# A two-layer mixture-of-experts kernel: sums and bias rows by accumulating transfers of GpSimd, spread on ScalarE, new orders on every engine

## The chip, the cores and the metric

The kernel runs on one core of a Trainium2 chip. A core has TensorE (PE in the profile; its weight loads are PEld), VectorE (DVE), ScalarE (ACT) and GpSimd (POOL), which compute, and SyncE (SP), which here only issues transfers. The metric is the device time of one launch in microseconds, the median of several runs.

## The reference

The input is 16 blocks of 256 tokens with 128 features, in float32. Cut to what matters:

```python
xn = layernorm(x)                                  # layer 0
f  = xn @ W.T + b
s  = softmax(f @ f.T + 0.01 * clip(|i - j|, 0, 10)) @ f
sh = (silu(xn @ gate.T) * (xn @ up.T)) @ down.T    # shared FFN
p  = sigmoid(xn @ router.T + routing_bias); top 2 of 8, shares w
m  = sum over the two experts of w_e * ((silu(xn @ g_e) * (xn @ u_e)) @ d_e)
x  = x + s * silu(sh + m)
xn = layernorm(x)                                  # layer 1
w  = xn @ Wqkv.T, 16 heads of 8
Pi = softmax over heads of temp * sum((w / |w| over tokens)^2)
attn = 1 / (1 + dots),  dots = sum over tokens of Pi_norm * w * w
s  = (-(w * Pi) * attn) @ Wout.T + bout
e  = argmax over 8 of an MLP on the block's last token
g  = silu(xn + 0.3 * ((gelu(xn @ W1[e] + b1[e]) @ W2[e] + b2[e]) @ Wo + bo))
x  = x + s * g
```

## The kernel before

Tokens lie in 32 tiles of 128 partitions. Two tiles are a block; four tiles (two blocks) are a chunk, c = 0 to 7. Each engine has its program written out by hand as a list of calls; a call is a step of a chunk, a block b or an expert unit u, and begins with waits on semaphores of the other engines. The order of the lists is thus the order of the work, and an engine that waits holds up all that stands behind it in its list. Transfers are issued by SP and, where rows are scattered, by GpSimd.

Layer 0. After the layernorm (XA), TensorE makes features, the gate and up products of the shared FFN and its down product, which lands in SH. VectorE ranks the tokens by expert; GpSimd then scatters each tile's rows, once for each of a token's two experts, to a scratch in DRAM (disp, L2412, 64 transfers). The scratch is read back as 71 units of 128 rows of one expert (fetch on SP). For each unit VectorE copies the expert's weights (choose_w, L1329), TensorE multiplies (gate_up, L580, down_e, L588), ScalarE scales the result by its share (L1968), and GpSimd scatters it to a second scratch, yc (scat, L2435), at a slot for each token: slot 0 for the first expert, slot 1 for the second. Units are ordered so that the chunks 0 to 2, 3 to 5, 6 and 7 become complete one after the other. collect(c) on SP brings both slots of a chunk back; VectorE adds the slots (add_results, L1363), adds SH (add_shared, L1368), and ScalarE takes silu (gated); gate_s multiplies by the attention's output and gate_x adds X (L1378).

Layer 1. Per chunk: statistics and norm1 (L1100) give xn in XA; turn1, proj, squares, heads, center, soft and share (L1438) lead to Pi. expand (L2421) writes Pi eight times side by side to XT, so that TensorE can spread it over the features. dots sums, attention(c) gives 1 / (1 + dots) (L1466 to L1471), attn_out (L1460) multiplies w by the spread Pi. weigh_out (L2018) on ScalarE makes a copy of Wout scaled by a block's attention, with a factor for each feature, and out1 multiplies by it on TensorE.

For the expert, select writes the index of the largest probability to SELI, in sets of 6, 6 and 4 blocks. expert1(b) on SP reads the index and loads that expert's W1 with its fused second matrix (WS, L312) and the bias row broadcast over the partitions (BB, L313). GpSimd adds BB to xn (add_bias, L2430). ff_up and a gelu (L2028), ff_out on TensorE and VectorE, a silu (gate1, L2038), end_s, end_x and the store follow. The fused matrices (W2 times Wo, the bias row through Wo) are made once by fuse and fuse_b on TensorE and stored to DRAM by SP.

Of the kernel before, what the change touches and what calls it, by code (L numbers as in the profile page):

```python
# [11 lines left out]
ALU = mybir.AluOpType  # L12
# [58 lines left out]
def program(nc, D, out):  # L71
    with ExitStack() as ctx:
# [3 lines left out]
        def sem(name):  # L76
# [64 lines left out]
        YC = xb_flat[:, 0:3072].rearrange("p (t s d) -> p t s d", s=2, d=128)  # L141
# [6 lines left out]
        BB = EP[:, 2, 512:1024].rearrange("p (c b i d) -> p c b i d", c=2, b=2, i=1)  # L148
# [3 lines left out]
        WOB = EP[:, 1, :].rearrange("p (b d) -> p b d", d=128)  # L152
# [16 lines left out]
        d_bb = [sem(f"d_bb{i}") for i in range(2)]  # L169
# [23 lines left out]
        s_selx, s_soft, s_px, s_wob, s_h1, s_g1 = (sem(n) for n in (  # L193
            "sel_exp", "soft", "pi_spread", "wout_weighted", "h1", "end_silu"))
# [23 lines left out]
        def results(c, s):  # L218
            return YC[:, 4 * (c % 3):4 * (c % 3) + 4, s, :]
# [23 lines left out]
        def _(e):  # L243
# [26 lines left out]
            def fetch(u):  # L270
# [10 lines left out]
                if j == 0:  # L281
                    row[g] = table(mybir.EngineType.SP, 1, u, ROWS - 128)
                e.dma_start(XS[:, g % 4, j, :], xs[bass.ds(row[g][j], 128), :]).then_inc(d_xs[g % 4], 16)

            def collect(c):
# [5 lines left out]
                if c >= 3:  # L291
                    e.wait_ge(s_ya, c - 2)
                e.dma_start(YC[:, 4 * (c % 3):4 * (c % 3) + 4, :, :].rearrange("p (b t) s d -> p b (t s d)", b=2),
                            yc.rearrange("(c b p q) d -> c p b (q d)", c=NC, b=2, q=4)[c]).then_inc(d_yt[c], 16)

            def expert1(b):
# [4 lines left out]
                if b == 0:  # L301
                    e.wait_ge(d_w1, 16)
                    e.wait_ge(d_fz, 64)
                    e.wait_ge(d_fb, 16)
# [8 lines left out]
                e.dma_start(BB[:, b // 2 % 2, b % 2, 0, :], bf[bass.ds(v, 1), :].broadcast_to([128, 128])).then_inc(d_bb[b // 2 % 2], 16)  # L313
# [47 lines left out]
            fetch(16)  # L361
            fetch(17)
# [8 lines left out]
            store_b()  # L371
# [2247 lines left out]
```

## Time and profile before

| | us |
|---|---|
| median of 3 runs (lowest to highest) | 378.95 (377.59 to 382.49) |
| profiled execution: its own time | 376.74 |
| its span | 374.9 |
| TensorE, weight loads | 283.9 (76%), 243.4 (65%) |
| VectorE | 221.6 (59%) |
| ScalarE | 191.6 (51%) |
| GpSimd | 156.2 (42%) |

The granted TensorE clock was 0.901 of full speed on the mean. Busy times are sums over the whole span; the span falls into stretches whose limits differ, so they are read stretch by stretch. For orientation: layer 0 up to the shared FFN reaches to about 135 us, with GpSimd's scatters in 27 to 62 and 84 to 135; attention and the first experts follow to 206; the experts go on to about 317; layer 1 begins beside them and runs alone to the end.

### The profile page before, as it was taken

Reading aid. Unit: us, or ns where it says so; the run is one execution under the profiler, and the core shown is the slowest. Engines: PE = TensorE matmul, PEld = TensorE weight load, DVE = VectorE, ACT = ScalarE, POOL = GpSimd, SP = SyncE. Lnnn points to the kernel's source line nnn. Section 1 sums busy time; section 2 is a strip of 40 time slices with the busy share of each in tenths; the row PEclk is TensorE's granted clock in tenths of the full one; section 3 lists DMA queues with packets and bytes.
Section 4 is the critical chain, followed back from the end, with each engine's and each line's share of the span. In section 5 each row is a group of like instructions: output and inputs, shape, how many; then the busy total and the mean of one; then the engine's idle time right before and its main releaser. Section 6 shows DMA issues by size and latency. Waiting matters only on the chain.

```text
span 374.9 us, 6870 instructions
## 1 busy us (share of the span) xinstructions
PE 283.9 (76%) x1982; PEld 243.4 (65%) x1982; DVE 221.6 (59%) x828; ACT 191.6 (51%) x443; POOL 156.2 (42%) x175
## 2 busy tenths in 40 slices
PE   7999103996630039999397898889987998898994
PEld 5667003763520039899396888889877985786993
DVE  5988201695111035865341544469728898999997
ACT  3877002441100044657233544356758988898983
POOL 2107772007777600003546346546752546443130
PEclk9999855999666559999879899999998999999998
DMA  7981110001122213000213422362227126562352
GB/s 226 347 306 46 55 50 21 2 2 50 52 62 73 64 50 79 3 0 25 62 52 95 160 74 71 96 210 79 79 85 224 53 73 155 184 152 63 85 197 86
DMA packets 31221, 36.03 MB, mean 96 GB/s; under 512 B 4792, under 2 KB 24386, under 8 KB 30928
## 3 DMA queue, kind: packets, MB, share of 16 engines
q1 hardware_dynamic: 26864, 27.13, 24.5%
q0 software_dynamic: 4320, 8.47, 6.7%
q8 instruction: 17, 0.28, 0.3%
q14 instruction: 20, 0.16, 0.1%
HBM read 22.97 MB, written 14.12 MB: 99 GB/s over the span
## 4 chain that ended last, share of the span: by engine, by line
PE 49%; another core or an unknown queue 23%; DVE 14%; ACT 5%; issue 5%; DMA 2%; SPq 0%; DVEq 0%; POOL 0%; ACTq 0%; POOLq 0%
PE PS L580 13%; PE PS L588 6%; PE PS L551 4%; PE PS L510 3%; PE PS L532 3%; PE PS L516 3%; PE PS L524 2%; PE PS L484 2%; PE PS L566 2%; PE PS L461 2%; DVE XA L1100 2%; DMA XS<-xs_scratch 1%; PE PS L609 1%; PE PS L688 1%
## 5 line engine op out<-in xcount | busy, mean ns | idle before, releaser
L2435 POOL DMA_INDIRECT yc_scratch<-YS,XS x71 | 73.2, 1031 | 107.8 <-ACT YS L1968 89.8
L580 PE MATMUL PS<-XG,XT 128*128 128x128 f32 x568 | 76.1, 284 | 7.5 <-DVE HHE L1317 4.3
L580 PEld LDWEIGHTS PS<-XG,XT 128*128 128x128 f32 x568 | 70.5, 199 | 10.1 <-issue 7.7
L1317 DVE TENSOR_TENSOR HHE<-EP,PS 128x256 f32<-128x256 f32 x71 | 28.7, 415 | 44.9 <-ACT EP L1961 28.6
L2412 POOL DMA_INDIRECT xs_scratch<-XA,POS x32 | 31.3, 979 | 48.3 <-DVE POS L1222 25.6
L588 PE MATMUL PS<-WE,HHE 128*128 x284 | 44.0, 291 | 6.8 <-DVE HHE L1317 5.3
L1961 ACT ACTIVATE EP<-PS 128x256 f32<-128x256 f32 x71 | 26.5, 388 | 37.0 <-PE PS L580 21.6
L588 PEld LDWEIGHTS PS<-WE,HHE 128*128 128x128 f32 x284 | 38.7, 203 | 9.4 <-issue 8.8
L551 PE MATMUL PS<-F,EP 128*128 128x129 f32 x128 | 17.8, 286 | 24.4 <-ACT EP L1937 24.4
L1968 ACT ACTIVATE YS<-PS,XS 128x128 f32<-128x128 f32 x71 | 25.4, 370 | 20.4 <-remote 10.0
L2412 POOL DMA_INDIRECT xs_scratch<-XB,POS x32 | 31.1, 972 | 9.7 <-issue 9.7
L1329 DVE COPY XT<-WE 128x512 f32 x71 | 29.9, 444 | 7.9 <-PE PS L580 5.7
L551 PEld LDWEIGHTS PS<-F,EP 128*128 128x128 f32 x128 | 16.5, 200 | 25.4 <-ACT EP L1937 25.0
L1306 DVE TENSOR_TENSOR EP<-EP,PS 128x512 f32<-128x512 f32 x16 | 10.9, 683 | 29.9 <-remote 21.3
L484 PE MATMUL PS<-WA,XT 128*128 128x137 f32 x64 | 10.6, 303 | 21.0 <-ACT XT L1907 21.0
L484 PEld LDWEIGHTS PS<-WA,XT 128*128 128x128 f32 x64 | 9.8, 209 | 25.3 <-ACT XT L1907 22.4
L532 PE MATMUL PS<-FT 128*128 128x256 f32 x64 | 19.5, 440 | 5.0 <-issue 5.0
L1119 DVE TENSOR_TENSOR F<-PS,WA 128x274 f32<-128x274 f32 x16 | 6.9, 439 | 26.2 <-remote 23.4
L1937 ACT ACT_TABLE_LOAD x1 | 1.3, 1283 | 39.7 <-remote 39.7
L1928 ACT ACTIVATE SH<-PS 128x512 f32<-128x512 f32 x8 | 4.7, 592 | 31.3 <-remote 28.2
L1100 DVE TENSOR_SCALAR XA<-X,MV,RS 128x128 f32<-128x128 f32 x64 | 19.3, 374 | 0.6
L510 PE MATMUL PS<-XT,WB 128*128 128x512 f32 x32 | 16.4, 604 | 3.6 <-issue 2.9
(222 smaller groups left out, 603.0 us busy)
## 6 DMA issues: line engine op xcount, KB each, us to landing
XS<-xs_scratch SPq DMA_DIRECT2D x71, 65.0 KB
XB<-yc_scratch SPq DMA_DIRECT2D x8, 512.0 KB, 4.5
WE<-in_we SPq DMA_DIRECT2D x1, 3072.0 KB, 14.0
X<-in_x SPq DMA_DIRECT2D x8, 256.0 KB, 5.2
out<-X SPq DMA_DIRECT2D x8, 256.0 KB, 2.5
S<-wf_scratch SPq DMA_DIRECT2D x7, 257.0 KB
XB<-wf_scratch SPq DMA_DIRECT2D x6, 257.0 KB, 4.3
yc_scratch<-YS,XS POOLq DMA_INDIRECT x71
```

The source lines that it names most:

```text
L484: m = e.matmul(PS[k][:, i * 137:(i + 1) * 137], tile(XT, 2 * b + i), WA[:, 0:137], start=True, stop=True)
L510: e.matmul(PS[k][:, :], WB[:, f * 128:(f + 1) * 128], tile(XT, 4 * c, 4), start=True, stop=True).then_inc(p_g, 1)
L532: m = e.matmul(PS[k][:, i * 256:(i + 1) * 256], tile(FT, 2 * b + i), tile(FT, 2 * b, 2), start=True, stop=True)
L551: m = e.matmul(PS[k][:, i * 129:(i + 1) * 129], PT[:, kb, j, i * 128:(i + 1) * 128], F[:, 2 * b + j, 0:129], start=j == 0, stop=j == 1)
L580: m = e.matmul(PS[k][:, f * 128:(f + 1) * 128], WC[:, u % 4, f * 128:(f + 1) * 128], XG[:, g % 2, j * 128:(j + 1) * 128], start=True, stop ...
L588: m = e.matmul(PS[k][:, 0:128], HHE[:, u % 3, f * 128:(f + 1) * 128], WE[:, bass.ds(reg[u // 4][u % 4] + (512 + f * 128), 128)], start=f = ...
L1100: m = e.tensor_scalar(XA[:, t, 0:128], X[:, t, :], MV[:, t, 0:1], RS[:, t:t + 1], ALU.subtract, ALU.mult)
L1317: e.tensor_tensor(HHE[:, u % 3, :], SGE[:, u % 3, :], PS[k][:, 256:512], ALU.mult).then_inc(s_hhe, 1)
L1329: e.tensor_copy(WC[:, u % 4, :], WE[:, bass.ds(reg[u // 4][u % 4], 512)]).then_inc(s_wc, 1)
L1961: e.activation(SGE[:, u % 3, :], PS[k][:, 0:256], ACT.Silu, bias=0.0, scale=1.0).then_inc(s_sge, 1)
L2412: e.indirect_dma_start(out=xs, out_offset=bass.IndirectOffsetOnAxis(ap=POS[:, s, t:t + 1], axis=0), in_=T[:, t, :], in_offset=None, bounds ...
L2435: e.indirect_dma_start(out=yc, out_offset=bass.IndirectOffsetOnAxis(ap=XS[:, g % 4, j, 128:129].bitcast(U32), axis=0), in_=YS[:, u % 8, :] ...
```

## The change

1. **add_first(c)**: GpSimd issues a transfer that adds slot 0 of the chunk's results onto SH where it lies. yc has all of slot 0 first, then all of slot 1. collect(c) brings only slot 1; add_results adds SH and slot 1; add_shared is gone.
2. **add_bias(b)**: GpSimd reads the expert's index into a register and issues a transfer that adds the bias row onto xn in XA. SP's second transfer in expert1 and VectorE's wait for GpSimd's sum go; ff_out waits for the transfers (d_bb).
3. **expand** is done by ScalarE instead of GpSimd.
4. **weigh_out** is gone: attn_out takes the attention as a factor for each partition and waits for it; out1 multiplies by Wout itself.
5. Registers with the units' rows are loaded eight at a time instead of four.
6. down_e(0) on ScalarE waits for the filling of the scratch.
7. The lists of all five engines have new orders.

```diff
+            def rows_of(c, s):
+                return yc.rearrange("(s c b p i) d -> s c p b (i d)", s=2, c=NC, b=2, i=2)[s, c]
...
             def collect(c):
...
-                e.dma_start(YC[:, 4 * (c % 3):4 * (c % 3) + 4, :, :].rearrange("p (b t) s d -> p b (t s d)", b=2),
-                            yc.rearrange("(c b p q) d -> c p b (q d)", c=NC, b=2, q=4)[c]).then_inc(d_yt[c], 16)
+                e.dma_start(slot1(c).rearrange("p (b i) d -> p b (i d)", b=2), rows_of(c, 1)).then_inc(d_yt[c], 16)
...
             def expert1(b):
...
-                if b >= 4:
-                    e.wait_ge(s_xnb, b // 2 - 1)
...
-                e.dma_start(BB[:, b // 2 % 2, b % 2, 0, :], bf[bass.ds(v, 1), :].broadcast_to([128, 128])).then_inc(d_bb[b // 2 % 2], 16)
...
             def out1(c, k, free=None, n=0):
-                e.wait_ge(s_wob, c + 1)
...
-                    m = e.matmul(PS[k][:, i * 128:(i + 1) * 128], tile(WT, 4 * c + i), WOB[:, (2 * c + i // 2) % 8, :],
+                    m = e.matmul(PS[k][:, i * 128:(i + 1) * 128], tile(WT, 4 * c + i), d_("wout"),
...
             def add_results(c):
...
-                e.tensor_tensor(four(F, c), results(c, 0), results(c, 1), ALU.add).then_inc(s_ya, 1)
-
-            def add_shared(c):
-                e.wait_ge(s_sh, c + 1)
-                e.wait_ge(s_ya, c + 1)
-                e.tensor_tensor(four(F, c), four(F, c), four(SH, c), ALU.add).then_inc(s_acc, 1)
+                e.wait_ge(d_sum[c], 16)
+                e.tensor_tensor(four(F, c), four(SH, c), slot1(c), ALU.add).then_inc(s_ya, 1)
...
             def attn_out(b, k):
...
-                e.tensor_tensor(w, pi(k), w, ALU.mult).then_inc(s_ot, 1)
+                e.wait_ge(s_attn, b // 2 + 1)
+                e.scalar_tensor_tensor(out=w, in0=pi(k), scalar=ATT[:, b:b + 1], in1=w, op0=ALU.mult, op1=ALU.mult).then_inc(s_ot, 1)
...
             def ff_out(c, k):
...
-                e.wait_ge(s_xnb, c + 1)
+                e.wait_ge(d_bb[c], 32)
...
-            def weigh_out(c):
...
-                    m = e.activation(WOB[:, b % 8, :], d_("wout"), ACT.Copy, bias=0.0, scale=ATT[:, b:b + 1])
+            def expand(c):
+                e.wait_ge(s_pi, c + 1)
+                if c >= 2:
+                    e.wait_ge(p_sp, 2 * c - 2)
+                for h in range(2):
+                    m = e.activation(PXP[c % 2][:, h, :].rearrange("p (i h d) -> p i h d", i=2, d=8),
+                                     bc(LG[:, c, 2 * h:2 * h + 2, :], [128, 2, 16, 8]), ACT.Copy, bias=0.0, scale=1.0)
+                m.then_inc(s_px, 1)
...
+            def add_bias(b):
+                c, g = b // 2, set_of(b // 2)
+                i = b - 2 * SETS[g]
+                if i == 0:
+                    e.wait_ge(s_chosen, g + 1)
+                if b == 0:
+                    e.wait_ge(d_fb, 16)
+                e.wait_ge(p_x1, c + 1)
+                v = nc.values_load(SELI[i:i + 1, g, 0:1], engines=(mybir.EngineType.Pool,), min_val=0, max_val=7,
...
+                e.dma_start(XA[:, 2 * b:2 * b + 2, 0:128], bf[bass.ds(v, 1), :].unsqueeze(1).broadcast_to([128, 2, 128]),
+                            accum_op=ALU.add).then_inc(d_bb[c], 16)
...
+            def add_first(c):
+                if c in SETS:
+                    last = DONES[set_of(c)]
+                    for u in range(last - 8, last):
+                        e.wait_ge(d_y[u % 8], 16 * (u // 8 + 1))
+                e.wait_ge(s_sh, c + 1)
+                e.dma_start(SH[:, 4 * c:4 * c + 4, :].rearrange("p (b i) d -> p b (i d)", b=2), rows_of(c, 0),
+                            accum_op=ALU.add).then_inc(d_sum[c], 16)
```

The first place is GpSimd after the last scatters of the experts' results. Before, expansions (XT<-C) and bias additions (XA<-XA,EP) stand there:

```order
L2435 DMA yc_scratch<-YS,XS 8192x128 [waits ys] x2
L2421 COPY XT<-C 128x256 [waits pe_spread,pi]
L2421 COPY XT<-C 128x256
L2430 ISA
L2430 TENSOR_TENSOR XA<-XA,EP 128x4x128 [waits d_bb0,pe_xt1]
L2430 TENSOR_TENSOR XA<-XA,EP 128x4x128 [waits d_bb1,pe_xt1]
L2421 COPY XT<-C 128x256 [waits pe_spread,pi]
L2421 COPY XT<-C 128x256
```

In the changed kernel the same place reads (SH<-yc_scratch is add_first, XA<-bf_scratch add_bias, TENSOR_LOAD the read of the index):

```order
L2421 DMA yc_scratch<-YS,XS 8192x128 [waits ys] x3
L2413 TENSOR_LOAD SELI [waits pe_xt1]
L2415 ISA
L2415 DMA XA<-bf_scratch 128x2x128
L2432 DMA SH<-yc_scratch 128x2x256 [waits d_y4,d_y3,d_y5,d_y2,d_y6,d_y1,shared_out,d_y0,d_y7]
L2432 DMA SH<-yc_scratch 128x2x256 [waits shared_out]
L2413 TENSOR_LOAD SELI [waits pe_xt1]
L2415 ISA
L2415 DMA XA<-bf_scratch 128x2x128
L2413 TENSOR_LOAD SELI [waits pe_xt1]
L2415 ISA
```

No computing is left there; transfers follow one another, the sums of chunks 6 and 7 behind the bias of block 3, and further biases behind them. The sums of chunks 0 to 5 stand among the scatters of the experts' results, the last of them before scat(58).

The second place is VectorE around its last step of the last expert, HHE<-EP,PS (hidden(70)). Before, three norm1 steps (a RECIPROCAL and four TENSOR_SCALAR) follow it, of which the first two are shown:

```order
L1317 TENSOR_TENSOR HHE<-EP,PS 128x256 [waits pe_y,silu_expert] x2
L1097 RECIPROCAL RS<-RS 128x4 [waits deviation1]
L1100 TENSOR_SCALAR XA<-X,MV,RS 128x128 [waits vector_steps]
L1100 TENSOR_SCALAR XA<-X,MV,RS 128x128 x3
L1097 RECIPROCAL RS<-RS 128x4 [waits d_fused,deviation1]
L1100 TENSOR_SCALAR XA<-X,MV,RS 128x128 [waits vector_steps]
```

Now they stand ahead of it, with a share behind:

```order
L1094 RECIPROCAL RS<-RS 128x4 [waits deviation1]
L1097 TENSOR_SCALAR XA<-X,MV,RS 128x128 [waits vector_steps]
L1097 TENSOR_SCALAR XA<-X,MV,RS 128x128 x3
L1094 RECIPROCAL RS<-RS 128x4 [waits d_fused,deviation1]
L1097 TENSOR_SCALAR XA<-X,MV,RS 128x128 [waits vector_steps]
L1097 TENSOR_SCALAR XA<-X,MV,RS 128x128 x3
...
L1094 RECIPROCAL RS<-RS 128x4 [waits d_fused,deviation1]
L1097 TENSOR_SCALAR XA<-X,MV,RS 128x128 [waits vector_steps]
L1097 TENSOR_SCALAR XA<-X,MV,RS 128x128 x3
L1314 TENSOR_TENSOR HHE<-EP,PS 128x256 [waits pe_y,silu_expert]
```

The three norm1 steps, one center and the sums of one block (L1438, L1444, in the part left out) moved ahead of it. On TensorE a turn1, a proj and two spreads moved ahead of the last expert in the same way.

The third place is the end of ScalarE's list. Before, two scalings of Wout (EP<-WD,SM) stand between the gelu of the last block and the last silu:

```order
L2038 ACT_TABLE_LOAD
L2038 ACTIVATE F<-F 128x4x128 [waits ffn_out]
L2018 ACTIVATE EP<-WD,SM 128x128 [waits pe_out1,attention]
L2018 ACTIVATE EP<-WD,SM 128x128
L2018 ACTIVATE EP<-WD,SM 128x128 [waits pe_out1,attention]
L2018 ACTIVATE EP<-WD,SM 128x128
```

Now the last expansion (XT<-C), the gelu steps and the silu steps alternate, with the table loads between them:

```order
L2006 ACTIVATE XT<-C 128x256 [waits pe_spread,pi]
L2006 ACTIVATE XT<-C 128x256
L2027 ACT_TABLE_LOAD
L2027 ACTIVATE F<-F 128x4x128 [waits ffn_out] x3
L2017 ACT_TABLE_LOAD [waits pe_ff_out]
L2017 ACTIVATE EP<-PS,XB 128x256 [waits pe_ff_up]
L2017 ACTIVATE EP<-PS,XB 128x256
L2017 ACTIVATE XT<-PS,S 128x256 [waits pe_ff_out,pe_ff_up]
L2017 ACTIVATE XT<-PS,S 128x256
```

Of ACT_TABLE_LOAD, 12 stand behind ScalarE's last scaling of an expert's result before, 13 now; over the whole list there are 35 in both.

## Rows read from the trace of the kernel before

**Rows 1.** The page, first part: busy us (share of the span) and instructions by engine.

```profile
PE 283.9 (76%) x1982; PEld 243.4 (65%) x1982; DVE 221.6 (59%) x828; ACT 191.6 (51%) x443; POOL 156.2 (42%) x175
```

**Rows 2.** Stretches: length, busy us (instructions) by engine, PE clock, DMA share, GB/s.

```profile
27.00:62.00 35.00, 11.68 (x68) 8.15 (x66) 11.41 (x52) 8.54 (x15) 23.58 (x24) 0.76 0.14 46
174.00:206.00 32.00, 23.84 (x181) 22.80 (x179) 10.81 (x33) 10.17 (x32) 18.57 (x19) 0.89 0.24 67
275.00:311.00 36.00, 31.73 (x256) 29.24 (x256) 27.16 (x103) 28.95 (x69) 16.25 (x16) 0.95 0.37 115
311.00:375.00 64.00, 55.58 (x408) 45.52 (x406) 57.49 (x238) 52.90 (x126) 21.12 (x29) 0.98 0.45 130
```

**Rows 3.** Waits of ScalarE, 27 to 62, then 174 to 206: us, times, longest.

```profile
ACT SH L1928 <- remote: 20.6, 1, 20.6
...
ACT YS L1968 <- remote: 10.0, 2, 8.9
```

**Rows 4.** The page's costliest groups (busy, mean ns, idle before): a scatter to the scratch.

```profile
L2412 POOL DMA_INDIRECT xs_scratch<-XB,POS x32 | 31.1, 972 | 9.7 <-issue 9.7
```

**Rows 5.** Groups of VectorE lines, 311 to 375 us: busy, mean ns, idle before.

```profile
L1460 DVE TENSOR_TENSOR FT<-PS,FT 128x256 f32<-128x256 f32 x16 | 6.6, 413 | 0.0
...
L1100 DVE TENSOR_SCALAR XA<-X,MV,RS 128x128 f32<-128x128 f32 x16 | 5.7, 430 | 0.1
...
L1466 DVE SCALAR_TENSOR_TENSOR SM<-SM 128x2 f32<-128x2 f32 x8 | 2.7, 343 | 0.0
L1438 DVE TENSOR_TENSOR C<-C,WA 128x64 f32<-128x64 f32 x8 | 2.4, 301 | 0.3
...
L1378 DVE TENSOR_TENSOR X<-X,F 128x512 f32<-128x512 f32 x2 | 2.3, 1170 | 0.0
...
L1368 DVE TENSOR_TENSOR F<-F,SH 128x512 f32<-128x512 f32 x2 | 1.3, 674 | 0.0
```

**Rows 6.** Groups of GpSimd lines, the same stretch.

```profile
L2430 POOL TENSOR_TENSOR XA<-XA,EP 128x512 f32<-128x512 f32 x8 | 11.3, 1423 | 6.2 <-DMA EP<-bf_scratch 6.1
L2421 POOL COPY XT<-C 128x256 f32<-128x256 f32 x16 | 5.9, 398 | 25.6 <-DVE C L1438 25.1 <-ACT YS L1968 0.4
```

**Rows 7.** Single lines: ns min/median/max, first and last start us.

```profile
L1466 DVE SCALAR_TENSOR_TENSOR SM<-SM x8: 139/153/1021, 321.8 to 367.0; 128x2 f32<-128x2 f32 x8
...
L1378 DVE TENSOR_TENSOR X<-X,F x8: 652/679/1667, 256.7 to 332.3; 128x512 f32<-128x512 f32 x8
...
L1438 DVE TENSOR_TENSOR C<-C,WA x8: 224/225/833, 312.5 to 361.4; 128x64 f32<-128x64 f32 x8
...
L1100 DVE TENSOR_SCALAR XA<-X,MV,RS x32: 329/343/1237, 263.7 to 340.5; 128x128 f32<-128x128 f32 x32
...
L2435 POOL DMA_INDIRECT yc_scratch<-YS,XS x71: 964/972/1684, 173.9 to 316.9; - x71
```

**Rows 8.** Timeline of GpSimd (start, us): a bias addition.

```profile
327.56 2.83 POOL L2430 TENSOR_TENSOR XA<-XA,EP 128x512 f32<-128x512 f32 x1 [4.28 <-DMA EP<-bf_scratch]
```

**Rows 9.** Groups of ScalarE lines, 311 to 375 us.

```profile
L2018 ACT ACTIVATE EP<-WD,SM 128x128 f32<-128x128 f32 x16 | 5.5, 391 | 1.1 <-DVE SM L1471 1.1
L2028 ACT ACT_TABLE_LOAD x4 | 5.1, 1283 | 0.1
...
L2028 ACT ACTIVATE XT<-PS,S 128x256 f32<-128x256 f32 x10 | 4.2, 483 | 0.0
...
L1987 ACT ACTIVATE F<-PS 128x256 f32<-128x256 f32 x10 | 3.8, 396 | 0.3 <-PE PS L609 0.3
```

**Rows 10.** Timeline of SP, transfers as issued (start, us).

```profile
351.04 0.33 SPq L312 DMA_DIRECT2D WB<-wf_scratch  x1
351.56 0.34 SPq L313 DMA_DIRECT2D EP<-bf_scratch  x1
...
355.71 0.82 SPq L312 DMA_DIRECT2D S<-wf_scratch  x1
```

**Rows 11.** Timeline of VectorE: add_results of chunks 6 and 7.

```profile
326.86 1.27 DVE L1363 TENSOR_TENSOR F<-XB 128x512 f32<-128x512 f32 x2
```

More of the change, by code:

```diff
@@ new lines, in _ @@
+            ff_up(6, 5, s_ot, 6)
+            proj(5, 4)
+            ff_up(7, 3, s_h1, 5)
+            ff_out(4, 0)
+            ff_out(5, 0)
+            ff_out(6, 5)
+            turn_h(4, 3, s_h1, 8)
+            ff_out(7, 5)
+            heads(5, 7)
+            spread(6, 4, s_w, 6)
+            spread(7, 2)
+            turn1(6, 0)
+            ff_up(8, 1)
+            ff_up(9, 7, s_ht, 6)
+            turn_h(5, 3)
+            turn1(7, 0, s_xt1, 7)
+            proj(6, 6)
+            ff_up(10, 3, s_ctr, 6)
@@ new lines, in _ @@
+            choose1(2, 4, s_ot, 7)
+            proj(7, 0)
+            choose2(2, 4)
+            spread(8, 2, s_ot, 8)
+            spread(9, 1)
+            heads(6, 7, s_h1, 10)
+            ff_out(8, 5)
+            ff_out(9, 5)
+            turn_h(6, 7)
+            out1(0, 3, s_h1, 11)
+            heads(7, 2, s_ot, 9)
+            ff_out(10, 1, s_ot, 10)
+            turn_h(7, 2)
+            out1(1, 4)
+            spread(10, 6)
+            spread(11, 0)
+            ff_up(11, 2, s_ctr, 8)
@@ L1814, in _ @@
+            sel_logits(1, 1)
+            ff_out(0, 7)
+            select(1)
+            dots(5, 5)
+            weigh(4)
             add_results(6)
             add_results(7)
-            add_shared(6)
-            add_shared(7)
-            ff_out(0, 0)
-            ff_out(1, 2)
+            attention(2)
             gate_s(6)
+            attn_out(4, 0)
+            attn_out(5, 5)
+            share(3)
+            ff_out(1, 1)
+            gate_x(6)
+            stats1(6)
             gate_s(7)
-            gate_x(6)
@@ L1861, in _ @@
+            dots(10, 6)
+            dots(11, 0)
+            end_s(0, 3)
+            end_s(1, 4)
+            attention(5)
+            end_s(2, 5)
+            attn_out(10, 6)
+            end_x(0)
             end_x(1)
-            center(7, 7)
             end_x(2)
+            dots(12, 3)
+            dots(13, 5)
+            attn_out(11, 0)
+            ff_out(5, 1)
+            attention(6)
+            dots(14, 4)
+            attn_out(12, 3)
+            end_s(3, 2)
+            end_s(4, 7)
@@ new lines, in _ @@
+            turn1(0, 7)
+            gate(60, 4)
+            turn1(1, 0)
+            down_e(58, 5)
+            turn_x(16, 6)
+            squares(0, 2)
+            turn1(2, 1)
+            keep(0, 2)
+            squares(1, 5)
+            gate(61, 4)
+            gated(3)
+            keep(1, 5)
+            gate(62, 7)
+            gate(63, 1)
+            down_e(59, 0)
+            heads(0, 3)
+            gated(4)
+            down_e(60, 4)
+            down_e(61, 5)
+            gate(64, 2)
```

1845 lines of the change are left out of this document (879 added, 966 removed).

## The prediction, made before the changed kernel was run

> **What bounds the kernel now.** I read the page's busy line first [rows 1]: TensorE works 283.9 of 374.9 us, VectorE 221.6, ScalarE 191.6, GpSimd 156.2. No engine is full over the whole span, so the averages decide nothing; the work by stretch does [rows 2]. Four kinds of stretch are to be seen in it. In 27 to 62 us (a second one like it is 84 to 135) GpSimd issues scatters of rows to the scratch back to back, and TensorE works only 11.68 of 35 us. In 174 to 206 us GpSimd is busy 58% of the time and TensorE 23.84 of 32. In 275 to 311, the end of layer 0's experts, TensorE works 31.73 of 36 and is the bound, VectorE 27.16. From 311 to the end layer 1 runs: VectorE 57.49, TensorE 55.58, ScalarE 52.90 of 64 us, all nearly full, VectorE most.
>
> Next the waits of ScalarE [rows 3]. In the GpSimd runs it waits 20.6 us at one instruction, and 8.9 us at another in 174 to 206, for a "remote" releaser, though the TensorE work it needs had ended by the records. I read this as: while GpSimd issues transfers without a pause, the news that a matmul is done arrives late. One such transfer takes 972 ns, with 9.7/32 = 0.30 us before it [rows 4]. That is the main danger of a change that gives GpSimd more of them.
>
> **The sum.** It is made against the profiled execution's own 376.74 us (span 374.9, 1.84 around it); the median of the three runs, 378.95, is 2.21 above, and I carry the difference over to it.
>
> 1. add_shared goes. Its eight VectorE additions took 0.67 us each; by the order six ran beside the experts, where TensorE is the bound, and are worth nothing now; two stood in the tail [rows 5]: 2 x 0.674 = **-1.35**.
>
> 2. GpSimd stops computing (16 expansions of 398 ns, 8 bias additions of 1423 ns [rows 6]). In the tail some VectorE lines are longer than their own medians: L1466 343 against 153 ns (8 times, 1.52 us), L1378 1170 against 679 (2, 0.98), L1438 301 against 225 (8, 0.61), L1100 430 against 343 (16, 1.39) [rows 5, 7]. Together 4.50 us. The stretched ones coincide with GpSimd's own computing: a bias addition starts at 327.56 and lasts 2.83 us against a mean of 1.42 [rows 6, 8]. VectorE is 0.9 busy there, so I count 0.9 of it: **-4.0** (ends 0 and -4.5).
>
> 3. Steps move ahead of the last expert. By the order VectorE does the three norm1 steps of chunks 3 to 5 before the last hidden instead of after: 12 rows of L1100, at their median of 343 ns (what lies above it is in term 2) 4.1 us [rows 7]. The stretch that receives them has 36 - 27.16 = 8.8 us free on VectorE but 4.3 free on TensorE [rows 2], and TensorE's steps that hang on them (a turn1, a proj, two spreads) come forward too. The cover is thus half there: **-2.1** (ends 0 and -4.1).
>
> 4. ScalarE takes the 16 expansions and loses the 16 weighings of 391 ns, 6.3 us. A ScalarE operation of 128x256 took 396 ns, the dearest operation of that shape 483 [rows 9]: 16 x 396 = 6.3, so the trade is even (0 to +1.5). By the order one table load more, 1283 ns [rows 9], falls behind the last expert. ScalarE has 11 us free of 64, so I count half: **+0.6**.
>
> 5. attn_out keeps its form, 128x256 from PSUM with a factor per row added: the plain form took 413 ns [rows 5], 0. It now waits for VectorE's own attention of its chunk; in the new order that stands ahead of it, so the price is order, not time. What waits behind it is out1 on TensorE, which no longer waits for ScalarE.
>
> 6. SP issues one transfer a block in place of two. Before, a block's weights and its bias row go out 0.52 us apart (351.04, 351.56), and the weights of the set's fourth block at 355.71 [rows 10]; with half the issues that is 3 x 0.52 earlier, some 2 us with the waits between. TensorE's hidden layer of the set waits for those weights, but VectorE has work meanwhile, so 0 (end -2). Collecting one slot instead of two halves 512 KB; add_results of the last chunks came at 326.86 [rows 11], ten us after the last scatter at 316.9 [rows 7], so that is covered as well. If GpSimd's accumulates are late, this is the place that is late next. The register loads by eight instead of by four lie beside other work: 0.
>
> 7. GpSimd issues 24 new transfers: 8 first results to SH, 16 bias rows to XA. How long one takes is not in the trace. The nearest row is a scatter of 128 rows, 0.97 [rows 4]; an accumulate has 256 pieces, so the other end is twice that, 1.94. I take the near end. Six of the first kind and three of the second stand among the scatters of the experts. There GpSimd goes from 16.25 of 36 busy to some 21 (five more at 0.97; 58%), the share of 174 to 206, where TensorE was idle 25% against 12% in 275 to 311 [rows 2]; 13% of some 12 us around the new transfers gives **+1.5** (ends 0 and the rival below).
>
> 8. The front, 0 to 135 us, has new orders on all engines, but GpSimd's runs of scatters set its length (24 of them in 27 to 62 [rows 2]) and keep their order: 0. For bounds I take 3 us either way, an eighth of the 23 us that TensorE stands idle in that run: what an earlier or later release of the runs could shift.
>
> Sum: -1.35 - 4.0 - 2.1 + 0.6 + 1.5 = -5.35. That is 371.4 for the profiled execution and **373.6** for the median, 1.4% less than now.
>
> **The rivals.**
>
> *All of it arrives.* Terms 1 to 3 come whole (-1.35 - 4.5 - 4.1 = -9.95), the GpSimd transfers and the table load hide, and SP's 2 us and up to 3 in front may come on top: -10 to -15, a median of 364 to 369, say 366.5. For it: VectorE is relieved where it is the fullest, and the chains of the bias and of out1 lose a hand-over each. Against it: TensorE's own work is unchanged, and it is 87% busy there. Chance 0.26.
>
> *Slower: GpSimd's runs come back in the tail.* By the order its last 14 accumulates stand back to back in groups of 4 (two sums, two biases), 6 (biases of set 1) and 4 (of set 2), with a register load between. The first run at 27 us shows what that does: TensorE at 11.68 of 35, 0.33, against 0.87 in the tail [rows 2], a loss of 0.62 of the time. With d for one accumulate and 0.3 between, as among the scatters [rows 4], the price is 14 x (d + 0.3) x 0.62. At d = 0.97 it is +11.0, and with the other terms (-6.85) the time is 383.1, no measurable change; at d = 1.94 it is +19.4, 391.5. It is slower by over 2% from d = 1.36. Taking d = 1.8: +18.2 - 6.85, so 390. For it: rows 3. Against it: in 275 to 311 GpSimd issues for 45% of the time, and TensorE still works 88% [rows 2]; and VectorE and ScalarE have queued work in the tail. Chance 0.21, of it 0.19 beyond 2%.
>
> *No change.* The holes beside the experts are taken up by GpSimd's new transfers (term 3 is 0, term 7 doubles to +3), ScalarE's longer share (+1.5) and the new table load (+1.3) count whole: -1.35 - 4.0 + 3 + 2.8 = +0.45, 379.4. Chance 0.08.
>
> *Late biases.* Scatters mostly take 972 ns, at most 1684 [rows 7]. If every accumulate in the busy tail took the latter, the last four would end 4 x 0.71 = 2.8 us later than I assume, and ff_out with them: 373.6 + 2.8 = 376.4. The Trainium skill, SBUF — State Buffer, section "SBUF: two separate sides", speaks for it: a transfer that GpSimd issues cannot get its descriptors written while VectorE holds the port pair both share, in fp32 copies from SBUF to SBUF above all. The trace bears it out weakly: the scatters run beside such copies, and their median stays at 972 ns. Chance 0.05.
>
> **Numbers.** The forecast has 0.40 (370 to 376.5, of it 0.08 below 371.4). 2%, about what a measurement of this kernel can tell from no change, is 371.4 to 386.5. Faster: 0.08 + 0.26 = 0.34. Slower: 0.19. Within: 0.47. The range of 8 in 10 reaches from 364, the far end of the first rival, to 386, short of the second's 390; the forecast's own is 370 to 376.5.
>
> **What would show it.** After the change L1466's line, L1100's and L1438's should have tail means near their medians (term 2), and GpSimd no compute at all. An accumulate's own duration decides between 0.97 and 1.94. TensorE should keep 85% or more from the last scatter to the end; at 60% or less, with ScalarE waiting on "remote", the slower rival holds. ScalarE's expansions should be 0.40 to 0.48 us. The prediction fails if the front moves by more than 3 us, which no term of mine would explain, or if add_results comes last, waiting for the sums in SH.

## The result

The changed kernel took 384.53 us, the median of 10 runs (382.97 to 387.74), beside 378.75 us of the kernel before (10 runs, 375.6 to 382.67). The ratio is 1.019, with an interval of 1.0142 to 1.0238. In a second comparison (a_again below) it was 1.0095 (1.0052 to 1.0138). So the kernel is slower, by some 1 to 2%. The prediction was 373.6, faster; the median lies at the far end of its range of 364 to 386, on the other side of no change.

The profiled execution took 384.98 us, its span is 383.3. The page's busy line and two of its rows of transfers (KB of each, median us from issue to landing; SH<-yc_scratch is add_first, XA<-bf_scratch add_bias):

```profile
PE 288.7 (75%) x1982; PEld 246.7 (64%) x1982; DVE 214.6 (56%) x820; ACT 191.8 (50%) x443; POOL 168.6 (44%) x175
...
SH<-yc_scratch POOLq DMA_DIRECT2D x8, 256.0 KB, 9.0
...
XA<-bf_scratch POOLq DMA_DIRECT2D x16, 128.0 KB, 8.0
```

TensorE, VectorE and ScalarE do about the work of before [rows 1], VectorE 7 us less. What is new is the last column: an accumulating transfer of 256 KB lands 9.0 us after its issue, one of 128 KB 8.0 us. The stretches of [rows 2], the last one to the new end:

```profile
27.00:62.00 35.00, 14.77 (x75) 10.23 (x73) 11.70 (x50) 6.30 (x10) 23.67 (x24) 0.80 0.14 47
174.00:206.00 32.00, 25.53 (x184) 24.01 (x183) 11.16 (x34) 10.24 (x32) 18.63 (x19) 0.84 0.33 100
275.00:311.00 36.00, 30.89 (x252) 27.40 (x252) 26.32 (x104) 27.79 (x73) 19.84 (x19) 1.00 0.43 106
311.00:384.00 73.00, 61.44 (x438) 50.53 (x436) 59.54 (x254) 59.79 (x137) 28.26 (x24) 0.96 0.60 132
```

The front is as it was; 27 to 62 us differs by what the new orders put there. In 275 to 311 TensorE works 30.89 us in place of 31.73. The last stretch is 9 us longer, with 61.44 of 73 us on TensorE (84%, before 87%), while the transfers' engines are busy 0.60 of the time against 0.45.

The scatters of the experts' results (ns, first and last start) place the loss:

```profile
L2421 POOL DMA_INDIRECT yc_scratch<-YS,XS x71: 965/972/1394, 173.8 to 321.7; - x71
```

They begin at 173.8 (173.9 before [rows 7]), and the last starts at 321.7 in place of 316.9: 4.8 us are lost beside the experts. Most of them lie among the last seven scatters (timeline of GpSimd, the first and the last of the seven before, then after with the last bias issue among them):

```profile
307.04 0.97 POOL L2435 DMA_INDIRECT yc_scratch<-YS,XS  x1 [2.64 <-ACT YS L1968]
316.92 0.98 POOL L2435 DMA_INDIRECT yc_scratch<-YS,XS  x1 [0.30 <-issue]
```

```profile
308.43 1.07 POOL L2421 DMA_INDIRECT yc_scratch<-YS,XS  x1 [0.30 <-issue]
317.30 1.39 POOL L2415 DMA_DIRECT2D XA<-bf_scratch  x1
321.71 0.97 POOL L2421 DMA_INDIRECT yc_scratch<-YS,XS  x1 [0.30 <-issue]
```

From the first to the last of them 13.3 us pass in place of 9.9. Two things stand in that time: GpSimd issues three bias rows, 1.3 to 1.4 us each, and VectorE comes late to the last step of the experts (input on ScalarE, last of the norm1 steps, last step):

```profile
316.64 0.38 ACT L1947 ACTIVATE EP<-PS 128x256 f32<-128x256 f32 x1
```

```profile
318.15 1.12 DVE L1097 TENSOR_SCALAR XA<-X,MV,RS 128x128 f32<-128x128 f32 x4
319.18 0.42 DVE L1314 TENSOR_TENSOR HHE<-EP,PS 128x256 f32<-128x256 f32 x1
```

The input is ready at 317.02, the step starts at 319.18, behind the norm1 steps that were moved ahead of it. Which of the two would cost how much alone was not run. Neither comes from the bytes that the transfers move: in a_thin and a_both_small (below), whose transfers move hardly any, the seven scatters take 13.3 and 13.8 us too. The granted clock in 206 to 275 us was 0.93 of full speed in this execution against 0.98 before; in a_again it was 0.98, and the last scatter starts at 319.5.

From the last scatter to the end 61.6 us pass in place of 58.0, 3.6 us more (61.5 in a_again):

```profile
316.90:374.90 58.00, 49.78 (x364) 42.00 (x363) 52.16 (x208) 47.34 (x107) 16.59 (x21) 0.98 0.42 124
321.70:383.30 61.60, 51.87 (x370) 42.99 (x368) 49.55 (x206) 49.21 (x109) 19.38 (x16) 0.96 0.58 128
```

The instructions are nearly as many as before (VectorE 206 and 208, TensorE 370 and 364), so no work was moved out of this part. The three norm1 steps had run ahead of the last scatter before as well:

```profile
308.04 0.74 DVE L1317 TENSOR_TENSOR HHE<-EP,PS 128x256 f32<-128x256 f32 x2
309.33 1.11 DVE L1100 TENSOR_SCALAR XA<-X,MV,RS 128x128 f32<-128x128 f32 x4
```

The chain of waits (start, us, what ran or was waited for) shows what the last part waits for:

```profile
321.71 2.34 DMA yc_scratch<-YS,XS
...
324.72 0.69 POOL SH L2432
325.48 9.54 DMA SH<-yc_scratch
335.14 0.69 DVE F L1361
...
360.35 5.99 DMA XB<-wf_scratch
366.39 1.13 PE PS L663 x4
```

The sum of chunk 6 or 7 is issued after the last scatter has landed, and takes 9.54 us to land; add_results stands behind it. Later the weights of the last set, a plain load by SP, take 5.99 us; two such loads took 4.4 at this place before. On VectorE (timeline, with the idle time before and its releaser) add_results waits, and all of VectorE's list behind it:

```profile
333.88 0.69 DVE L1361 TENSOR_TENSOR F<-SH,XB 128x512 f32<-128x512 f32 x1 [2.40 <-DMA SH<-yc_scratch]
335.14 0.69 DVE L1361 TENSOR_TENSOR F<-SH,XB 128x512 f32<-128x512 f32 x1 [0.57 <-DMA SH<-yc_scratch]
```

Before, add_results of these chunks started at 326.86 with no wait [rows 11], ten us after the last scatter; now it starts at 333.88, twelve after it.

### The profile page after: what moved, and what is told of

Same layout as the page of the kernel before. It is cut to its first block, busy times and chain, and to the rows that moved or that the text cites. A ratio compares the mean times of both kernels' runs of the same rounds, so it can differ in the third digit from the quotient of the medians.

```text
span 383.3 us, 6818 instructions
## 1 busy us (share of the span) xinstructions
PE 288.7 (75%) x1982; PEld 246.7 (64%) x1982; DVE 214.6 (56%) x820; ACT 191.8 (50%) x443; POOL 168.6 (44%) x175
## 3 DMA queue, kind: packets, MB, share of 16 engines
q0 software_dynamic: 10848, 12.66, 15.1%
## 4 chain that ended last, share of the span: by engine, by line
PE 45%; another core or an unknown queue 23%; DVE 8%; issue 8%; DMA 7%; ACT 4%; POOL 3%; DVEq 1%; POOLq 0%; SPq 0%; ACTq 0%
PE PS L578 11%; PE PS L586 5%; DMA SH<-yc_scratch 4%; PE PS L548 4%; PE PS L529 3%; PE PS L507 3%; PE PS L513 2%; PE PS L674 2%; PE PS L663 2%; PE PS L521 2%; PE PS L481 2%; POOL yc_scratch L2421 2%; PE PS L458 2%; DMA XB<-wf_scratch 2%
## 5 line engine op out<-in xcount | busy, mean ns | idle before, releaser
L2421 POOL DMA_INDIRECT yc_scratch<-YS,XS x71 | 72.2, 1017 | 101.6 <-ACT YS L1956 81.0
L578 PE MATMUL PS<-XG,XT 128*128 128x128 f32 x568 | 78.3, 289 | 9.5 <-ACT XG L1938 3.9
L578 PEld LDWEIGHTS PS<-XG,XT 128*128 128x128 f32 x568 | 72.7, 203 | 11.9 <-issue 7.1
L586 PE MATMUL PS<-WE,HHE 128*128 x284 | 45.8, 294 | 7.9 <-DVE HHE L1314 5.6
L2415 POOL DMA_DIRECT2D XA<-bf_scratch x16 | 20.7, 1620 | 23.5 <-DVE SELI L1423 22.3
L481 PE MATMUL PS<-WA,XT 128*128 128x137 f32 x64 | 11.1, 315 | 21.9 <-issue 14.2
L1097 DVE TENSOR_SCALAR XA<-X,MV,RS 128x128 f32<-128x128 f32 x64 | 18.4, 364 | 0.6
L1893 ACT ACTIVATE XT<-PS 128x512 f32<-128x512 f32 x8 | 4.7, 590 | 27.9 <-remote 25.9
L529 PE MATMUL PS<-FT 128*128 128x256 f32 x64 | 17.7, 414 | 0.0
## 6 DMA issues: line engine op xcount, KB each, us to landing
WE<-in_we SPq DMA_DIRECT2D x1, 3072.0 KB, 13.8
```

What stands on the lines that cost most here:

```text
L481: m = e.matmul(PS[k][:, i * 137:(i + 1) * 137], tile(XT, 2 * b + i), WA[:, 0:137], start=True, stop=True)
L529: m = e.matmul(PS[k][:, i * 256:(i + 1) * 256], tile(FT, 2 * b + i), tile(FT, 2 * b, 2), start=True, stop=True)
L578: m = e.matmul(PS[k][:, f * 128:(f + 1) * 128], WC[:, u % 4, f * 128:(f + 1) * 128], XG[:, g % 2, j * 128:(j + 1) * 128], start=True, stop ...
L586: m = e.matmul(PS[k][:, 0:128], HHE[:, u % 3, f * 128:(f + 1) * 128], WE[:, bass.ds(reg[u // 8][u % 8] + (512 + f * 128), 128)], start=f = ...
L2415: e.dma_start(XA[:, 2 * b:2 * b + 2, 0:128], bf[bass.ds(v, 1), :].unsqueeze(1).broadcast_to([128, 2, 128]), accum_op=ALU.add).then_inc(d_b ...
L2421: e.indirect_dma_start(out=yc, out_offset=bass.IndirectOffsetOnAxis(ap=XS[:, g % 4, j, 128:129].bitcast(U32), axis=0), in_=YS[:, u % 8, :] ...
```

## The experiments

Each kernel was compared with the kernel before on the same chip; a ratio is to that one. "After" is the changed kernel. A single profiled execution varies by 2 or 3 us from one to the next, so the size of an effect is taken from ratios, and the traces tell only where waits stand.

**What it is about the transfers.** Theory A: they land late and fill the DMA engines. Theory B: GpSimd's issuing holds up the others. Theory C: the new orders are slow by themselves.

a_plain drops `accum_op=ALU.add` from both transfers:

```diff
-                            accum_op=ALU.add).then_inc(d_bb[c], 16)
+                            ).then_inc(d_bb[c], 16)
```

> The changed kernel with its 24 GpSimd transfers as plain writes of the same bytes (they overwrite SH and xn in place of adding, so the sums are not made). Theory A (the accumulating transfers read and write their target, fill the DMA engines, and land 8 to 9 us after issue, so that add_results, the bias of ff_out and the loads of the experts' weights come late): a plain write lands in about 4 us in place of 8 to 9, and the kernel goes to 378 to 381 from 384.5. Theory B (GpSimd's issuing itself delays TensorE's news, whatever is transferred): the issue takes the same 1.4 to 1.6 us, and the time stays at 383 to 386. Theory C (the new orders are slow by themselves): 383 to 386 too, with landings that are short.

Measured: 0.9958 (0.9921 to 0.9994). The loss is gone without the adding. This run alone does not tell A from B, though: the plain transfers land earlier, but GpSimd's issue is shorter too (the last section has both). Nor does it bear out all of theory A. Its last stretch has the transfers' engines as busy as the changed kernel's (0.61 of the time, against 0.60), and a load of expert weights into S took 5.9 us at the median (4.5 in a_again); its row of 311 us to the end:

```profile
311.00:379.30 68.30, 58.52 (x408) 48.47 (x408) 56.34 (x241) 56.39 (x129) 15.93 (x21) 0.96 0.61 136
```

From its last scatter to the end 60.9 us pass, nearly as many as in the changed kernel. So what it gained, it gained ahead of that, and busy DMA engines alone do not make the loss.

a_bias_small, a_first_small and a_both_small cut one or both to a single partition:

```diff
-                e.dma_start(XA[:, 2 * b:2 * b + 2, 0:128], bf[bass.ds(v, 1), :].unsqueeze(1).broadcast_to([128, 2, 128]),
+                e.dma_start(XA[0:1, 2 * b:2 * b + 2, 0:128], bf[bass.ds(v, 1), :].unsqueeze(1).broadcast_to([1, 2, 128]),
...
-                e.dma_start(SH[:, 4 * c:4 * c + 4, :].rearrange("p (b i) d -> p b (i d)", b=2), rows_of(c, 0),
+                e.dma_start(SH[0:1, 4 * c:4 * c + 4, :].rearrange("p (b i) d -> p b (i d)", b=2), rows_of(c, 0)[0:1],
```

> The changed kernel with each of the 16 bias transfers cut to one partition of 128 (the bias of the other tokens is left out). Theory A: the 16 bias transfers are most of the traffic in the last 60 us (2 MB), so add_results of chunks 6 and 7 and the weights of the last set come some 3 us earlier each; 377 to 380. Theory C: 383 to 386.

> The changed kernel with each of the 8 transfers of first results cut to one partition of 128 (the first expert's results of the other tokens are left out). Theory A: add_results of chunks 6 and 7 no longer wait 9 us behind their transfers, and the ones of chunks 1 to 5 come at once; 379 to 382. Theory C: 383 to 386.

> The changed kernel with all 24 accumulating transfers cut to one partition of 128 (bias and first results of the other tokens are left out). Theory A: what the orders and the relieved engines are worth without the transfers' cost; 371 to 375, near the forecast of 373.6. Theory C: 382 or more.

Measured: 0.9974 (0.9931 to 1.0017), 1.0134 (1.0072 to 1.0196), 0.9850 (0.9823 to 0.9878). With the transfers all but gone the same orders are 1.5% faster than before: theory C falls as the explanation of the whole. The bias transfers matter most: on this one chip they cost 2.8% with the sums cut (a_first_small against a_both_small), the sums 1.2% with the bias cut (a_bias_small against a_both_small). With the bias transfers there, cutting the sums gains nothing that can be told, and a_first_small came out where theory C had put it, not where theory A had; the trace of a_first_small shows what still waits (waits of TensorE from the last scatter to the last set's choice: us in total, times, longest):

```profile
PE PS L663 <- DMA XB<-wf_scratch: 4.0, 1, 4.0
PE PS L663 <- DMA S<-wf_scratch: 1.3, 1, 1.3
```

TensorE's hidden layer waits 4.0 and 1.3 us for expert weights, plain loads by SP that share the DMA engines with the bias. With both cut, no such wait is left.

a_thin keeps the number of pieces and cuts each to 8 bytes; a_again is the changed kernel once more, for comparison on the same chip:

```diff
-XA[:, 2 * b:2 * b + 2, 0:128], bf[bass.ds(v, 1), :].unsqueeze(1).broadcast_to([128, 2, 128])
+XA[:, 2 * b:2 * b + 2, 0:2], bf[bass.ds(v, 1), 0:2].unsqueeze(1).broadcast_to([128, 2, 2])
...
-rearrange("p (b i) d -> p b (i d)", b=2), rows_of(c, 0),
+rearrange("p (b i) d -> p b (i d)", b=2)[:, :, 0:2], rows_of(c, 0)[:, :, 0:2],
```

> The changed kernel with the same 24 accumulating transfers in the same 256 pieces each, but 8 bytes a piece in place of 512 or 1024 (most of the bias and of the first results is left out). Theory A (bytes that are read, added and written fill the DMA engines): close to the kernel whose transfers were cut to one partition, 0.98 to 0.99 of before. Theory B (the 256 pieces: GpSimd takes 1.4 to 1.6 us to issue them, and each piece is a packet of its own whatever its size): 1.01 to 1.02, as the change itself, with issue times unchanged.

> The changed kernel once more, on the chip of the next three kernels, as what they are compared with: 1.014 to 1.024 of the kernel before, as measured first.

Measured: a_again 1.0095, below what I expected of it, and a_thin 0.9971 (0.9928 to 1.0014): 1.2% less than the changed kernel on the same chip. GpSimd's issuing is the same in the two (groups of GpSimd, busy and mean ns; after first, beside which a_again has 1608 and 1407 ns, then a_thin):

```profile
L2415 POOL DMA_DIRECT2D XA<-bf_scratch x16 | 20.7, 1620 | 23.5 <-DVE SELI L1423 22.3 <-issue 1.2
L2432 POOL DMA_DIRECT2D SH<-yc_scratch x8 | 10.5, 1408 | 2.0 <-issue 1.3 <-DMA yc_scratch<-YS,XS 0.7
```

```profile
L2415 POOL DMA_DIRECT2D XA<-bf_scratch x16 | 20.7, 1713 | 19.8 <-DVE SELI L1423 18.6 <-issue 1.2
L2432 POOL DMA_DIRECT2D SH<-yc_scratch x8 | 10.5, 1406 | 2.0 <-issue 2.0
```

The same issue times, 1.4 and 1.6 to 1.7 us, and yet no loss against before: the issue is not what cost, and theory B falls as the main cause. What went with the bytes is the DMA engines' share of the last stretch, 0.43 against 0.60 in a_again, 2 to 3 us of each landing, and 3.7 us of the part behind the last scatter, 57.8 against 61.5. a_thin lies between what the two theories expected, and still above a_both_small (0.985, on another chip), so the 256 pieces may have a price too. In a_thin a transfer of 2 KB still took 5.9 to 6.2 us to land, in a_both_small about 3; but GpSimd's issue is shorter there as well (0.83 and 1.04 us), so what of that price is the issue is not shown.

**One part of the change alone, in the kernel before.** b_bias_dma takes over add_bias(b) as it stands in the change, at the places of the eight additions. b_first_dma takes over add_first, the new layout and add_results, behind the same scatters as in the change.

> The kernel before with one part of the change alone: the 16 bias rows added by GpSimd's accumulating transfers, at the places of the eight additions; all else, orders included, as before. Without the additions at all the kernel took 0.9935. If the transfers' traffic and late landing are the cause: 1.005 to 1.02, some 4 to 10 us above that. If their cost comes only with the new orders: 0.99 to 1.0.

> The kernel before with another part alone: the eight chunks' first results added to SH by GpSimd's accumulating transfers (behind the same scatters as in the change, those of chunks 6 and 7 behind the last), SP brings slot 1 only, add_shared is gone. Without add_shared the kernel took 1.001. If the sums' landing of 7 to 9 us is covered, as the comparison in the changed kernel says: 0.998 to 1.004. If it counts in the tail: 1.005 to 1.015.

Measured: b_bias_dma 1.0353 (1.0271 to 1.0434). b_first_dma: four runs between 392.85 and 401.42 us, against 382.02, the median of 7 (no interval): 3 to 5% more. The profiled execution of b_bias_dma, whose rows follow, took 388.76, 1.8% above 382.02. Both are dearer than in the change itself, far above what I expected. The waits of VectorE name it, in b_bias_dma from 230 us on, then its last such wait:

```profile
DVE F L1474 <- DMA XA<-bf_scratch: 11.8, 3, 6.0
```

```profile
376.87 0.69 DVE L1474 SCALAR_TENSOR_TENSOR F<-PS,XA 128x512 f32<-128x512 f32 x1 [6.05 <-DMA XA<-bf_scratch]
```

ff_out waits three times for the bias, 11.8 us, the last time 6.05 us, until ten us ahead of the end. Its place in GpSimd's list has a part in this: the last four biases stand behind an expansion, are issued from 370.12 on and land 6.1 us later. In b_first_dma:

```profile
DVE F L1367 <- DMA SH<-yc_scratch: 13.8, 5, 7.2
```

```profile
260.64 0.69 DVE L1367 TENSOR_TENSOR F<-SH,XB 128x512 f32<-128x512 f32 x1 [7.18 <-DMA SH<-yc_scratch]
261.25 0.41 DVE L1320 TENSOR_TENSOR HHE<-EP,PS 128x256 f32<-128x256 f32 x1
```

add_results waits 13.8 us in five places; at 260.64 a hidden step of the experts (L1320) stands behind it, so the experts wait too. This is one half of theory A, the late landing, seen directly. In the changed kernel only 4.3 us of such waits are left on VectorE from 206 us on. That the new orders, with add_results and ff_out further back, are why the whole change loses less than either half alone fits this, but was not tested apart.

**What the relief was worth.** In the kernel before: b_no_shared leaves out the calls of add_shared, b_bias_tiny does GpSimd's bias addition on one column, b_both_less both.

```diff
-                e.tensor_tensor(xn, xn, BB[:, c % 2, :, :, :].broadcast_to([128, 2, 2, 128]), ALU.add).then_inc(s_xnb, 1)
+                e.tensor_tensor(xn[:, :, :, 0:1], xn[:, :, :, 0:1], BB[:, c % 2, :, :, 0:1].broadcast_to([128, 2, 2, 1]), ALU.add).then_inc(s_xnb, 1)
```

> The kernel before without its eight add_shared (the shared FFN's result is left out of the sum). Term 1 of the prediction by itself. If six of the eight are hidden and two count, as predicted: -1.35 us, 0.996. If all count: -5.4 us, 0.986. If VectorE is not the bound of the tail either: 1.0.

> The kernel before with GpSimd's eight bias additions on one column of 128 (the bias of the other features is left out); SP's loads stay. The larger part of term 2 by itself (11.3 of GpSimd's 17.2 us of computing). If VectorE's stretched lines count as predicted: some -3 us, 0.992. If TensorE bounds the tail: 0.998 to 1.002.

> The two edits of the runs before this together. If VectorE is the bound of the tail: -4.5 us or more, 0.988. If TensorE and ScalarE follow at once: no more than the better of the two alone.

Measured: 1.0009 (0.9972 to 1.0046), 0.9935 (0.9890 to 0.9979), 0.9911 (0.9867 to 0.9954). The additions of VectorE are worth nothing that can be told; GpSimd's are worth 2.5 us, near what I expected. In b_both_less the two most stretched lines of the tail are back at their medians (groups of VectorE, 311 us to the end; [rows 5, 7] before):

```profile
L1438 DVE TENSOR_TENSOR C<-C,WA 128x64 f32<-128x64 f32 x8 | 1.8, 224 | 0.3
...
L1466 DVE SCALAR_TENSOR_TENSOR SM<-SM 128x2 f32<-128x2 f32 x8 | 1.2, 150 | 0.0
```

a_first_dve is a_bias_small with the first results brought and added as in the kernel before.

> The changed kernel with the bias transfers cut to one partition (bias left out of the other tokens), and the first results brought by SP and added by VectorE as before. Against the kernel with the same cut and the sums by GpSimd's transfers (0.997): if the transfers of first results cost more than the additions they replace, 0.985 to 0.995; if less, 1.0 to 1.01.

Measured: 0.9969 (0.9925 to 1.0013), the same as a_bias_small, though on another chip. In the new orders, and with the bias out of the way, no gain of the sums as transfers over the additions that they replace is to be seen. Across chips a difference of 1% tells little: the two ratios of the changed kernel lie that far apart.

**Other ways for the bias and the sums.** a_both_back and a_both_back2 have both sums as in the kernel before, in the new orders; they differ in where GpSimd's additions stand.

> The changed kernel with both sums done as before (SP brings both slots and the bias rows, VectorE adds SH, GpSimd adds the bias), so that what is left of the change is its orders, the spread on ScalarE and the scaled shares. Theory A: without the accumulating transfers the rest is a gain; VectorE has 8 additions and GpSimd's disturbance back, so 0.985 to 1.0 of before. Theory C (the orders are what is slow): 1.01 or more.

> The changed kernel with both sums done as before (SP brings both slots and the bias rows, VectorE adds SH, GpSimd adds the bias), and GpSimd's eight bias additions behind its last scatter, where they hold no scatter up; in the run before this they stood among the scatters, and GpSimd waited 43 us at them. Theory A (only the accumulating transfers cost): 0.99 to 1.0 of before. Theory C (the new orders cost by themselves, once the relief is taken back): 1.01 to 1.02.

Measured: 1.0230 (1.0122 to 1.0338) and 1.0181 (1.0109 to 1.0254). So the rest of the change with the old sums is slower than the kernel before, as theory C expected. This does not price the orders alone: GpSimd waits 43 and 39 us for bias rows there (SP, which loads them, waits for the choice of the expert, for TensorE, and 4 and 10 us for GpSimd's earlier additions), and ff_out stands behind. How much of the 1.8% is that, I can't tell.

a_pe_bias, a_pe_bias67 and b_pe_bias let TensorE add the bias:

```diff
+                e.wait_ge(d_bb[b % 8], 16 * (b // 8 + 1))
+                e.matmul(PS[k][:, 256 * h:256 * h + 256].rearrange("p (i d) -> p i d", i=2), ONE[0:1, 0:128],
+                         BROW[:, b % 8, :].unsqueeze(1).broadcast_to([1, 2, 128]), start=True, stop=False)
```

> The changed kernel with the bias put in by TensorE: SP loads one row of 512 bytes a block, and a matmul of one row (256 columns) opens each block's sum in PSUM; GpSimd's 16 bias transfers are gone, the 8 of first results stay. TensorE gets 16 matmuls of some 0.44 us, 7 us, of which it has 13% free in the tail. Theory A: near the kernel with the bias transfers cut to one partition (0.997), plus what TensorE's 7 us cost: 0.995 to 1.01. Theory C: 1.01 to 1.02.

> As the kernel with the bias on TensorE, and the first results of chunks 6 and 7 brought by SP and added by VectorE (two additions more of 0.68 us), so that only the six accumulating transfers beside the experts are left. Theory A: 0.5 to 1% less than with all eight, since add_results of these chunks no longer waits 9 us for GpSimd's transfers: 0.985 to 1.0. If the sums of chunks 6 and 7 were covered anyway: no less, 1.0 to 1.01.

> The kernel before with the bias put in by TensorE in the same way; GpSimd's eight additions (11.3 us) and SP's 16 broadcast rows of 64 KB are gone. If GpSimd's computing costs VectorE what its stretched lines show (4.5 us less what the expansions still take): 0.985 to 0.995 with TensorE's 7 us hidden, 1.0 if they are not.

Measured: four runs between 386.31 and 394.43 against 378.68 us (no interval), 1.0283 (1.0212 to 1.0354), 1.0191 (1.0116 to 1.0266). All missed. In b_pe_bias the matmuls, two instructions each, cost 11.1 us, not 7 (group of TensorE, 311 us on), and TensorE is busy for all of 320 to 356, where it had 2.4 us free before (length, busy us of TensorE first):

```profile
L675 PE MATMUL PS<-EP,ONE 1*128 1x256 f32 x32 | 11.1, 426 | 0.0
```

```profile
320.00:356.00 36.00, 36.00 (x224) 26.21 (x223) 26.84 (x130) 30.58 (x72) 2.95 (x8) 1.00 0.31 90
```

The kernel is 7.2 us longer than before, in spite of the relief of GpSimd: with these matmuls TensorE is the bound of that stretch.

b_scaled is the kernel before with attn_out scaled and the scalings of Wout gone, VectorE's attention(c) moved ahead of attn_out:

> The kernel before with one part of the change: ScalarE's 16 scalings of Wout are gone, attn_out takes the attention as a factor, and VectorE's attention of a chunk stands ahead of its attn_out (TensorE waits for attn_out where it takes the same PSUM bank again). If ScalarE's work in the tail counts, 6.3 us less of it give 0.985 to 0.995; if VectorE alone is the bound there, 0.995 to 1.005; over 1.01 if the later attn_out holds TensorE's banks.

Measured: 1.0222 (1.0113 to 1.0331). It does not tell the worth of ScalarE's 6.3 us, since attn_out comes later and TensorE must wait for it at each bank that it takes again. The trace shows only 1.2 us of such waits on TensorE and 3.4 on its weight loads, so the 2.2% are not explained by them alone; that part of the change needs its own orders.

No kernel of these that does the whole sum is clearly faster than the kernel before.

## Why the prediction was wrong, step by step

**Term 7 failed, and term 6 with it.** I priced an accumulating transfer by what it costs GpSimd to issue, between 0.97 and 1.94 us. It measured 1.41 and 1.62, within the bounds, and was not the main cost (a_thin). What the runs show in its place is a cost after the issue: the transfer lands 8 to 9 us later, engines that work in order stand at it (11.8 and 13.8 us where each half is alone), and with its bytes cut the loss is gone (a_thin), most of it behind the last scatter. How much of that is the landing itself and how much the busy DMA engines beside other loads is not shown. For all this I had no term; term 6 called the collection of the last chunks covered, since add_results came ten us after the last scatter. Those ten us were the cover of a transfer of 4 us; a chain of 2.3 us (the scatter's landing), 0.7 (the issue) and 9.5 does not fit into it. The sign of failure that the prediction named, add_results waiting for the sums in SH, came (2.40 and 0.57 us). It is not the larger part, though: a_first_small has no such wait and is no faster (1.0134). From a_both_small (0.985) to the changed kernel (1.0095 and 1.019) lie 2.5 to 3.4%, 9 to 13 us, not measured on one chip, where the term said +1.5.

The Trainium skill, DMA: Bandwidth & Descriptors, section "Anatomy of one DMA — SWDGE (gpsimd) path", fits a transfer issued by GpSimd as 2.0 us plus its bytes over 436 KB per us; for 256 KB that is 2.6 us, an estimate by that page. These traces differ: 9.0 us accumulating, 7.4 plain, in stretches where other transfers run as well; the transfers cut to one partition, of 1 and 2 KB, took about 3 us, where the same fit would make it 2.0, again an estimate.

**Term 1 was mis-sized, if narrowly.** -1.35 was forecast, and the additions are worth nothing that can be told alone (1.0009, with an interval of 1.4 us either way); beside the relief of GpSimd they were worth 0.9 us (b_both_less against b_bias_tiny), within the noise. That TensorE does not gain what VectorE gains may be why; it is not shown.

**Term 2 held as far as it was measured.** GpSimd's additions alone, 11.3 of its 17.2 us of computing, gave 2.5 us, of -4.0 for all of it. In the changed kernel those lines are no longer stretched (groups of VectorE, 311 us to the end; against [rows 5]):

```profile
L1454 DVE SCALAR_TENSOR_TENSOR FT<-PS,SM,FT 128x256 f32<-128x256 f32 x16 | 7.4, 478 | 0.5
...
L1097 DVE TENSOR_SCALAR XA<-X,MV,RS 128x128 f32<-128x128 f32 x20 | 5.8, 380 | 0.2
...
L1371 DVE TENSOR_TENSOR X<-X,F 128x512 f32<-128x512 f32 x3 | 2.1, 685 | 0.0
...
L1431 DVE TENSOR_TENSOR C<-C,WA 128x64 f32<-128x64 f32 x7 | 1.6, 225 | 0.2
...
L1460 DVE SCALAR_TENSOR_TENSOR SM<-SM 128x2 f32<-128x2 f32 x8 | 1.2, 154 | 0.1
```

L1460, L1431 and L1371 answer to L1466, L1438 and L1378 of before: 154, 225 and 685 ns in place of 343, 301 and 1170, at their medians [rows 7]. L1097 answers to L1100, 380 in place of 430.

**Term 3 had its place wrong.** It moved steps out of the tail by the order of the list, but by the trace the three norm1 steps had run at 309.3 to 314.1, ahead of the last scatter at 316.9. Now they stand in the way of the last expert's step, which comes 2.2 us after its input, and the part behind the last scatter has as many instructions as before. The -2.1 has no support there; the order was not run without it.

**Terms 4 and 6's SP half** were not measured one by one. The sum of all terms but the seventh was -6.85 us, 1.8%; with the transfers cut to a partition the same kernel gained 1.5%. That these are close is in part luck, as terms 1, 3, 4 and 5 were each off. Term 4: an expansion on ScalarE took 423 ns, between the 396 and 483 of [rows 9]; 16 x 0.032 is +0.5 in place of 0. **Term 5** was 0, and attn_out (L1454) takes 478 ns in place of 413: 16 x 0.065 = +1.0. **Term 8** was right: the last scatter of the two long runs started at 128.3 (before 128.9), the first scatter of results at 173.8 (173.9).

**The rivals.** The slower one came on the right side by another way: its runs of GpSimd did not slow TensorE to a third, TensorE kept 84% in the last stretch, and a_thin, with the same runs, is no slower than the kernel before. The fourth, late biases, named the right place with a price of 2.8 us, since it too counted the issue and not the landing; that the scatters keep their median of 972 ns beside VectorE's copies is no support for it. No change, at 379.4, is the nearest in number, but by other terms. What remains open is the price of the new orders alone, and how the cost divides between the pieces, the bytes and the issue, which were in part compared across chips.

## What to carry to other kernels

Price a transfer by its landing in the stretch where it will run, beside the transfers that run there, and not by its issue; then ask which in-order engine will wait for it and what stands behind that. Work that an engine does in 0.68 us, though it is nearly full, can be cheaper than a transfer that takes 9 us: alone in the kernel before, the sums as transfers cost 3 to 5%, while leaving out the additions gained nothing. And before a part of one engine's work is taken away, leave it out once on the chip: here eight additions were worth nothing that could be told.

## What was not expected of the hardware

Here the transfers that add moved in many small packets. After, the software queue has 10848 packets for 12.66 MB, in a_plain 5728 for the same bytes; before there were 4320. With 24 transfers that is 272 packets each when they add, 59 on the mean when they only write. GpSimd's issue falls with it, from 1.41 and 1.62 us to 0.77 and 0.72 (a_plain, first results and bias), and yet the plain ones landed only after 7.4 and 6.7 us.
